# Batched cross-attention in fp32 on one core: one packed input array, a batch's context rows loaded ready-made instead of turned on TensorE

## The diff under test

The host puts x^T, ctx^T and the ctx rows (77 keys, then 13 and 32 of them repeated, 128 rows in all) of a batch side by side in one array, and one DMA a batch brings them in; batch 0 still comes in parts. The rows add 256 KB to a batch's load of 1,178 KB. PE no longer turns ctx, and POOL no longer lays it out. ACT copies the high part of ctx out of SBUF instead of PSUM; its place in the step moves from the front to the end, behind `complete_probs`. The low part of ctx (`low_ctx`) moves from DVE to POOL, behind `normalise`. The freed PSUM bank makes `pT_ps` double. On DVE the order in a step becomes: max, add chunks 0 and 1, reciprocal, both low parts of the probabilities, add chunks 2 and 3.

```diff
@@ -81,8 +81,10 @@
         def semaphore(name):
             return stack.enter_context(nc.semaphore(name))
 
-        x_sb = [sbuf(f"x_sb{s}", [P, T, C, P]) for s in range(UNROLL)]
-        ctxT_sb = [sbuf(f"ctxT_sb{s}", [P, C, K]) for s in range(UNROLL)]
+        packed_sb = [sbuf(f"packed_sb{s}", [P, X + KT + N]) for s in range(UNROLL)]
+        x_sb = [tile[:, 0:X].rearrange("p (t c q) -> p t c q", t=T, c=C) for tile in packed_sb]
+        ctxT_sb = [tile[:, X:X + KT].rearrange("p (c k) -> p c k", c=C) for tile in packed_sb]
+        ctxN_sb = [tile[:, X + KT:X + KT + N] for tile in packed_sb]
         identity = sbuf("identity", [P, P])
         neg_max = [sbuf(f"neg_max{s}", [P, T]) for s in range(2)]
         exps = [sbuf(f"exps{s}", [P, T, K]) for s in range(2)]
...
@@ -90,19 +92,15 @@
         inv_sum = [sbuf(f"inv_sum{s}", [P, T]) for s in range(2)]
 
         probs = [sbuf(f"probs{s}", [P, T, P]) for s in range(2)]
-        ctx_cols = [sbuf(f"ctx_cols{s}", [P, C, P]) for s in range(2)]
-
         pT = [[sbuf(f"pT{s}_{n}", [P, R], F32R) for n in range(2)] for s in range(2)]
         ctx = [[sbuf(f"ctx{s}_{n}", [P, C * P], F32R) for n in range(2)] for s in range(2)]
 
         scores = [psum(f"scores{s}", [P, 512]) for s in range(2)]
-        pT_ps = psum("pT_ps", [P, 512])
-        ctx_ps = psum("ctx_ps", [P, 512])
+        pT_ps = [psum(f"pT_ps{s}", [P, 512]) for s in range(2)]
         context = [psum(f"context{c}", [P, R]) for c in range(C)]
 
-        x_loaded = [semaphore(f"x_loaded{s}") for s in range(UNROLL)]
-        ctx_loaded = [semaphore(f"ctx_loaded{s}") for s in range(UNROLL)]
-        first_loaded = [None] + [semaphore(f"first_loaded{t}") for t in range(1, T)]
+        loaded = [semaphore(f"loaded{s}") for s in range(UNROLL)]
+        first_loaded = [semaphore(f"first_loaded{t}") for t in range(T)]
         stored = [semaphore(f"stored{s}") for s in range(UNROLL)]
         identity_zeroed = semaphore("identity_zeroed")
...
@@ -146,13 +142,14 @@
         @block.sync
         def _(sp):
             def load(b):
-                sp.dma_start(ctxT_sb[b.slot][:], ctxT[b.index]).then_inc(ctx_loaded[b.slot], DMA)
                 if b.offset > 0:
-                    sp.dma_start(x_sb[b.slot][:], xT[b.index]).then_inc(x_loaded[b.slot], DMA)
+                    sp.dma_start(packed_sb[b.slot][:], packed[b.index]).then_inc(loaded[b.slot], DMA)
                     return
 
+                sp.dma_start(packed_sb[0][:, X:X + KT + N], packed[0, :, X:X + KT + N]).then_inc(loaded[0], DMA)
                 for t in range(T):
-                    sp.dma_start(x_sb[0][:, t], xT[0, :, t]).then_inc(first_loaded[t] if t else x_loaded[0], DMA)
+                    part = slice(t * C * P, (t + 1) * C * P)
+                    sp.dma_start(packed_sb[0][:, part], packed[0, :, part]).then_inc(first_loaded[t], DMA)
 
             def store_by_chunk(b):
...
@@ -191,13 +188,6 @@
             pool.wait_ge(identity_zeroed, 1)
             nc.gpsimd.affine_select(out=identity[:], in_=identity[:], compare_op=ALU.not_equal, fill=1.0,
                                     base=0, pattern=[[-1, P]], channel_multiplier=1).then_inc(identity_ready, 1)
-
-            def arrange_ctx(b):
-
-                cols, source = ctx_cols[b.parity], ctxT_sb[b.slot]
-                nc.gpsimd.tensor_copy(cols[:, :, 0:K], source[:])
-                nc.gpsimd.tensor_copy(cols[:, :, K:K + Z], source[:, :, 2 * Q:K])
-                nc.gpsimd.tensor_copy(cols[:, :, 3 * Q:P], source[:, :, 0:Q]).then_inc(ctx_cols_ready, 1)
 
             def wait_for_sums(b):
                 if b.offset >= 2:
@@ -216,60 +206,49 @@
                                                    scale.to_broadcast(list(source.shape)), ALU.mult)
                 last.then_inc(probs_ready, 1)
 
+            def low_ctx(b):
+
+                stack0, stack1 = ctx[b.parity]
+                pool.wait_ge(ctx_high_ready, b.index + 1)
+                nc.gpsimd.tensor_tensor(stack1[0:K, :], ctxN_sb[b.slot][0:K, :], stack0[0:K, :].bitcast(F32),
+                                        ALU.subtract).then_inc(ctx_low_ready, 1)
+
             def step(i, t):
-
-                b = Batch(i, t + 1)
-                pool.wait_ge(ctx_loaded[b.slot], b.round * DMA + DMA)
-                if t >= 1:
-                    pool.wait_ge(ctx_turned, b.index - 1)
                 wait_for_sums(Batch(i, t))
                 normalise(Batch(i, t))
-                arrange_ctx(b)
-
-            pool.wait_ge(ctx_loaded[0], DMA)
-            arrange_ctx(Batch(0, 0))
-            steps(pool, step, end=B - 1)
-            wait_for_sums(Batch(0, B - 1))
-            normalise(Batch(0, B - 1))
+                if t >= 1:
+                    low_ctx(Batch(i, t - 1))
+
+            steps(pool, step, end=B)
+            low_ctx(Batch(0, B - 1))
 
         @block.tensor
         def _(pe):
 
             pe.wait_ge(identity_ready, 1)
 
-            pe.wait_ge(pads_zeroed, 6)
+            pe.wait_ge(pads_zeroed, 4)
 
             def score(b):
-                pe.wait_ge(ctx_loaded[b.slot], b.round * DMA + DMA)
-                pe.wait_ge(x_loaded[b.slot], b.round * DMA + DMA)
+                pe.wait_ge(loaded[b.slot], b.round * DMA + DMA)
                 if b.offset >= 2:
 
                     pe.wait_ge(exps_ready, b.index - 1)
                 for t in range(T):
-                    if b.offset == 0 and t > 0:
+                    if b.offset == 0:
                         pe.wait_ge(first_loaded[t], DMA)
...
-                if b.offset >= 1:
-
-                    pe.wait_ge(ctx_low_ready, b.index)
-                for c in range(C):
-                    last = nc.tensor.transpose(ctx_ps[:, c * P:(c + 1) * P], ctx_cols[b.parity][:, c, :],
-                                               identity[:])
-                last.then_inc(ctx_turned, 1)
-
             def turn_probs(b):
                 pe.wait_ge(probs_ready, b.index + 1)
-                if b.offset >= 1:
-
-                    pe.wait_ge(probs_stacked, b.index)
+                if b.offset >= 2:
+
+                    pe.wait_ge(probs_stacked, b.index - 1)
                 for t in range(T):
-                    last = nc.tensor.transpose(pT_ps[:, t * P:(t + 1) * P], probs[b.parity][:, t, :],
+                    last = nc.tensor.transpose(pT_ps[b.parity][:, t * P:(t + 1) * P], probs[b.parity][:, t, :],
                                                identity[:])
...
@@ -287,8 +266,6 @@
                     last.then_inc(context_ready, 1)
 
             def step(i, t):
-                if t >= 1:
-                    turn_ctx(Batch(i, t - 1))
                 score(Batch(i, t))
                 if t >= 1:
                     turn_probs(Batch(i, t - 1))
@@ -296,7 +273,6 @@
                     attend(Batch(i, t - 2))
 
             steps(pe, step, end=B)
-            turn_ctx(Batch(0, B - 1))
             attend(Batch(0, B - 2))
             turn_probs(Batch(0, B - 1))
...
@@ -309,21 +285,22 @@
 
             def high_ctx(b):
                 stack0, stack1 = ctx[b.parity]
-                act.wait_ge(ctx_turned, b.index + 1)
+                rows = ctxN_sb[b.slot]
+                act.wait_ge(loaded[b.slot], b.round * DMA + DMA)
                 if b.offset >= 2:
 
                     act.wait_ge(context_ready, b.index * C - C)
-                copy(stack0[:], ctx_ps[:])
-                copy(stack1[3 * Q:P, :], ctx_ps[Q:2 * Q, :]).then_inc(ctx_high_ready, 1)
+                copy(stack0[:], rows)
+                copy(stack1[3 * Q:P, :], rows[Q:2 * Q, :]).then_inc(ctx_high_ready, 1)
 
             def high_probs(b):
                 act.wait_ge(probs_turned, b.index + 1)
-                copy(pT[b.parity][1][:], pT_ps[:]).then_inc(probs_high_ready, 1)
+                copy(pT[b.parity][1][:], pT_ps[b.parity][:]).then_inc(probs_high_ready, 1)
 
             def complete_probs(b):
 
                 act.wait_ge(probs_low_ready, b.index + 1)
-                copy(pT[b.parity][0][0:K, :], pT_ps[0:K, :]).then_inc(probs_stacked, 1)
+                copy(pT[b.parity][0][0:K, :], pT_ps[b.parity][0:K, :]).then_inc(probs_stacked, 1)
 
             def exponentiate(b):
 
@@ -338,12 +315,11 @@
                 last.then_inc(exps_ready, 1)
 
             def step(i, t):
-                if t >= 1:
-                    high_ctx(Batch(i, t - 1))
-                    high_probs(Batch(i, t - 1))
                 exponentiate(Batch(i, t))
                 if t >= 1:
+                    high_probs(Batch(i, t - 1))
                     complete_probs(Batch(i, t - 1))
+                    high_ctx(Batch(i, t - 1))
 
             steps(act, step, end=B)
             high_ctx(Batch(0, B - 1))
...
@@ -354,7 +330,7 @@
         def _(dve):
 
             for s in range(2):
-                for tile in (probs[s][:, :, K + Z:3 * Q], ctx_cols[s][:, :, K + Z:3 * Q], ctx[s][1][2 * Q:3 * Q, :].bitcast(F32)):
```

(82 more changed lines are left out.)

## The program it belongs to

```python
x         # (64, 512, 512) float32
ctx_1024  # (64, 77, 512)  float32

def reference(x, ctx_1024):
    scores  = jnp.einsum('brd,bfd->brf', x, ctx_1024)
    weights = jax.nn.softmax(scores, axis=-1)
    context = jnp.einsum('brf,bfd->brd', weights, ctx_1024)
    return x + context
```

## Baseline

| | |
|---|---|
| time, median of 3 runs | 429.15 us (426.16 to 429.31) |
| span of the profiled execution | 423.2 us |
| PE busy | 408.0 us (96%) |
| DVE busy | 344.2 us (81%) |
| ACT busy | 224.9 us (53%) |
| POOL busy | 134.1 us (32%) |
| TensorE clock granted, mean | 0.997 of full |
| DMA, whole span | 144.45 MB, 341 GB/s |
| DMA from 100 to 200 us | 361 GB/s, the 16 engines 0.99 busy |
| DMA from 10 to 15 us (loads only) | 426 GB/s |
| PE transposes of ctx, four of one batch | 0.60 us |
| DVE reciprocal of the row sums | 178 ns |
| DVE low part of ctx, 77x512 | 687 ns |

### One profiled run, no edit

One profiled execution on the slowest core, in us unless ns is written; L12 is line 12 of the kernel. 1 busy time (PEld: TensorE's weight loads), 2 busy tenths in 40 slices (PEclk: granted clock), 3 DMA queues, 4 the chain that ended last, 5 costly groups with the idle time before them and its releaser, 6 DMA issues.

```text
span 423.2 us, 9921 instructions
## 1 busy us (share of the span) xinstructions
PE 408.0 (96%) x3072; PEld 382.4 (90%) x3072; DVE 344.2 (81%) x582; ACT 224.9 (53%) x769; POOL 134.1 (32%) x390
## 2 busy tenths in 40 slices
PE   4999999999999999999999999999999999999991
PEld 4999999999999999999999999999999999999971
DVE  1178888888888888888888888888888898888885
ACT  1265645555555565555555556556455555555651
POOL 1132332333233233233223323323323332332330
PEclk9999999999999999999999999999999999999998
DMA  7997999999999999999999999999999999964438
GB/s 266 418 414 268 387 358 357 366 368 354 349 390 353 352 378 357 354 363 365 357 356 377 353 343 391 354 353 371 361 343 375 366 364 343 385 249 198 186 130 280
DMA packets 32027, 144.45 MB, mean 341 GB/s; under 512 B 3216, under 2 KB 15504, under 8 KB 16016
## 3 DMA queue, kind: packets, MB, share of 16 engines
q1 hardware_dynamic: 32016, 144.32, 93.0%
HBM read 77.20 MB, written 67.11 MB: 341 GB/s over the span
## 4 chain that ended last, share of the span: by engine, by line
PE 96%; DVE 1%; DMA 1%; issue 0%; ACT 0%; DVEq 0%; SPq 0%
PE scores L252 55%; PE context L285 27%; PE pT_ps L272 7%; PE ctx_ps L262 7%; DMA x_sb<-xT 1%; DVE x_sb L364 1%; DVE pT L369 1%; ACT pT L308 0%; DVEq L74 0%; SPq L149 0%; DVE inv_sum L403 0%
## 5 line engine op out<-in xcount | busy, mean ns | idle before, releaser
L252 PE MATMUL scores<-ctxT_sb,x_sb 128*128 128x77 f32 x2048 | 243.1, 278 | 5.8 <-DMA x_sb<-xT 5.8
L252 PEld LDWEIGHTS scores<-ctxT_sb,x_sb 128*128 128x128 f32 x2048 | 240.3, 196 | 5.8 <-issue 5.8
L364 DVE TENSOR_TENSOR x_sb<-context,x_sb 128x512 f32<-128x512 f32 x256 | 170.5, 688 | 29.2 <-PE context L285 25.1
L308 ACT ACTIVATE pT<-pT_ps 128x512 fp32r<-128x512 f32 (+1 forms) x128 | 76.3, 596 | 177.6 <-DVE pT L369 95.6
L215 POOL TENSOR_TENSOR probs<-exps,inv_sum 128x308 f32<-128x308 f32 (+2 forms) x192 | 82.9, 460 | 273.9 <-DVE inv_sum L403 273.9
L285 PE MATMUL context<-pT,ctx 128*128 128x512 f32 x512 | 133.5, 402 | 3.7 <-DVE x_sb L364 3.7
L285 PEld LDWEIGHTS context<-pT,ctx 128*128 128x128 f32 x512 | 91.2, 189 | 20.7 <-issue 4.1
L369 DVE TENSOR_TENSOR pT<-pT_ps,pT 64x512 fp32r<-64x512 f32 (+1 forms) x128 | 88.4, 691 | 5.6 <-ACT pT L308 1.6
L336 ACT ACTIVATE exps<-scores,neg_max 128x77 f32<-128x77 f32 x256 | 79.5, 331 | 11.4 <-DVE neg_max L395 11.4
L308 ACT ACTIVATE ctx<-ctx_ps 128x512 fp32r<-128x512 f32 (+1 forms) x128 | 75.0, 586 | 0.8
L369 DVE TENSOR_TENSOR ctx<-ctx_ps,ctx 77x512 fp32r<-77x512 f32 x64 | 43.9, 687 | 20.4 <-ACT ctx L308 20.4
(11 more groups left out here) (9 smaller groups left out, 2.2 us busy)
## 6 DMA issues: line engine op xcount, KB each, us to landing
x_sb<-xT SPq DMA_DIRECT2D x63, 1024.0 KB, 6.5
outT<-x_sb SPq DMA_DIRECT2D x62, 1024.0 KB, 4.7
ctxT_sb<-ctxT SPq DMA_DIRECT2D x64, 154.0 KB, 4.6
outT<-x_sb SPq DMA_DIRECT2D x8, 256.0 KB, 3.5
x_sb<-xT SPq DMA_DIRECT2D x4, 256.0 KB, 4.8
```

Of the source, the lines that this page charges most:

```text
L252: last = nc.tensor.matmul(tiles(scores[b.parity])[:, t, :], x_sb[b.slot][:, t, c, :], ctxT_sb[b.slot][:, c, :], start=(c == 0), stop=(c == ...
L308: return nc.scalar.activation(out, in_, ACT.Copy)
L364: nc.vector.tensor_tensor(x, context[c][:].rearrange("p (t r) -> p t r", t=T), x, ALU.add).then_inc(chunk_added, 1)
```

## Forecast, written ahead of the run

The prediction took the loop from `attend` to `attend`, 6.77 us through DVE, ACT and POOL, as the bound. It summed 429.15 + 34 (pace) + 0.6 (first load) = 464 us and forecast 463 us, between 449 and 476.

## On the chip

The edit cost 9.6% of the run time.

The changed kernel takes 468.32 us (467.86 to 468.6), the kernel before 429.23 us beside it (426.16 to 429.45): 1.096 times as long, 95% interval 1.091 to 1.102. The profiled execution spans 466.6 us where that of before spanned 423.2 us. The spans differ by 43 us and the medians by 39: a span is 1.8 us shorter than the time of its run (466.6 beside 468.46), so the profiled execution of before took an estimated 425 us (423.2 + 1.8), the lower end of that kernel's runs on record, 425.33 to 429.45 us.

A forecast was written before the change was run, and what follows sets the result against it.

The forecast's parts named there:

- The loop, and its length: From one `attend` to the next, through DVE, ACT and POOL: 0.75 + 3.06 + 1.67 + 1.04 + 0.25 = 6.77 us.
- PE waiting for the low part of ctx in every step: On PE before `attend`: a wait of 1.1 us in every step for `low_ctx` on POOL.
- POOL's subtraction: `low_ctx` on POOL, last in the loop: about 1.04 us for 512 elements at 1.66 ns an element.
- The pace: Time a batch in the steady state: 0.53 us slower than before, 64 x 0.53 = 34 us.
- ACT's three copies: ACT's last copy of the probabilities and two of ctx, in the loop: 1.67 us.
- the stretch on DVE: Add, add at 0.72 us each, reciprocal 0.20, two low parts, in the loop: 3.06 us.
- PE's own work in a step: PE without the four transposes, 0.60 us a batch: 5.64 us where the pace was 6.24.
- the rival: POOL's subtraction and ACT's copies come early, loop under 5.64 us: 38 us gained, 391 us; faster by over 1%: 0.06.
- DMA keep up at 2.52 MB a batch: Loads and stores: 372 GB/s needed; even at 361 a batch takes 6.97 us, mostly absorbed by seven batches of lead.
- the heavier first load: Batch 0's load at the start carries 256 KB more: 0.6 us added.

## Looking back

### Why the prediction was right, and where its terms were off

The main cause of the slowdown, from 429 to 468 us, is a loop that the new order closes. The change moved the making of ctx's high part on ACT to the end of the step, behind the last copy of the probabilities, and the low part to POOL behind that. `attend` of the next batch needs that low part at once. So from one `attend` (the products of probabilities and ctx on PE) to the next everything stands in a row: context to the first add, two adds, reciprocal, two low parts on DVE, three copies on ACT, the subtraction on POOL. That row is 6.83 us long, while PE has only 5.80 us of work in a step. With one edit, ACT's two ctx copies moved back to the front of its step and so made one batch earlier, the changed kernel took 403.4 us instead of 468.3, on the same data and operations. That is also 0.946 times the kernel before, so what the change takes off PE is a gain, and the order of ACT's step alone turned it into a loss.

**The loop, and its length.** Forecast was 6.77 us against 6.24 before, and PE waiting for the low part of ctx in every step. Measured: 6.83 us and that wait in 62 steps, 50.5 us of idle PE in all. With POOL's subtraction done on half the columns the operation took 0.54 us less, the pace went from 6.83 to 6.30 us and the time from 468.3 to 434.5 us, which shows that the operation lies on the loop. The pace is 0.59 us a batch slower than before, not 0.53, and this holds over 60 steps and not 64, as the first and last batches run differently: 60 x 0.59 = 35 us, where 34 were forecast. That the two agree so closely is partly luck.

**Inside the loop three terms were off and nearly cancelled, which was luck.** POOL's subtraction was taken as 1.04 us, from the slope of its operations with a broadcast operand, 1.66 ns an element. It took 1.26 us, 0.22 more. With 256 columns it took 724 ns and with 512 columns 1,262 ns: 2.10 ns an element for two full operands. The two kinds differ in more than the broadcast (multiply or subtract, 128 partitions or 77), and which difference costs the time was not tried. The Trainium skill, "GPSIMD Engine Reference", section "3.1 Elementwise — side-by-side cycle accounting", gives about 2.6 cycles an element for two inputs and calls it the read-port floor; at the 1.2 GHz of its specifications that is an estimate of 2.17 ns. The 2.10 of the subtraction agrees within 4%, the 1.66 with a broadcast operand lies below it.

ACT's three copies took 1.76 us where 1.67 were forecast: the two of ctx took 618 and 627 ns out of SBUF where they took 585 and 587 out of PSUM, 33 and 40 ns more. The Trainium skill, "VectorE: DVE Perf Modes", in the section on the TRN2 errata, lists 52 more fixed cycles for ScalarE from SBUF than from PSUM, at its 1.2 GHz an estimate of 43 ns. The trace roughly agrees.

On the other side the stretch on DVE, forecast as 3.06 us, took 2.82 (206.16 to 208.98). The forecast gave each add 0.72 us. Back to back, the two adds take 1.29 us together, and the reciprocal starts 1.21 us after the first. The trace of before had such a pair:

```profile
204.31 1.29 DVE L364 TENSOR_TENSOR x_sb<-context,x_sb 128x512 f32<-128x512 f32 x2
```

With 0.76 us to the first add and 0.23 for the handovers the measured loop is 0.76 + 2.82 + 1.76 + 1.26 + 0.23 = 6.83 us.

**PE's own work in a step** was put at 5.64 us, by taking off the full 0.60 us that the four transposes of ctx show. With the loop open PE ran without a gap at 5.79 to 5.81 us a batch, so the transposes had cost 0.44 us. The timeline of before explains it:

```profile
208.62 0.60 PE L262 MATMUL ctx_ps<-identity,ctx_cols 128*128 128x128 f32 x4
...
209.06 3.69 PE L252 MATMUL scores<-ctxT_sb,x_sb 128*128 128x77 f32 x32
```

The scores start 0.44 us after the transposes, while the transposes' row ends only at 209.22. Rows of PE overlap, and starts are what may be subtracted. This term bore on the rival, the fast outcome put at 391 us: the kernel with its loop open takes 403. It did not bear on the sum, since PE waited: 1.03 us a step by the starts, where 1.1 were forecast.

**DMA.** The forecast let DMA keep up at 2.52 MB a batch, and it did, at 367 to 369 GB/s. With the rows of ctx loaded only once, 256 KB a batch less, the kernel took 468.93 us at the same pace of 6.83 us.

**Start and end were the missing part.** The forecast added 0.6 us for the heavier first load. That step was wrong: the first product started at 4.92 us instead of 5.84. But the fourth batch's scores start at 30.18 us against 28.10, and from the end of the last scores to the end of the span it is 23.1 us against 17.0. That is 2.1 + 6.1 us. With 35 us from the pace it makes 43 us, the whole difference of the two spans. `attend` of the last batch but one shows most of what the end costs, first in the kernel after, then in the kernel before:

```profile
444.60 2.10 PE L264 MATMUL context<-pT,ctx 128*128 128x512 f32 x8 [0.69 <-POOL ctx L213]
...
451.37 3.78 PE L264 MATMUL context<-pT,ctx 128*128 128x512 f32 x8 [4.67 <-POOL ctx L213]
```

```profile
406.39 2.08 PE L285 MATMUL context<-pT,ctx 128*128 128x512 f32 x8
...
409.79 2.43 PE L285 MATMUL context<-pT,ctx 128*128 128x512 f32 x8 [0.89 <-DVE x_sb L364]
```

The loop runs once more, 6.77 us from one `attend` to the next, but PE has no scores left to fill it and idles 4.67 us of it; before, the same two stood 3.40 us apart. After that wait PE works at a lower clock, and this `attend` and the transposes behind it take longer. The windows over the end of the kernel after and of the kernel before (us, PE, PEld, DVE, ACT, POOL, granted clock, DMA share, GB/s) show the clock, 0.50, which is 1.2 of 2.4 GHz:

```profile
445.00:450.00 5.00, 1.70 (x8) 1.06 (x6) 4.04 (x7) 2.59 (x8) 1.29 (x3) 0.96 0.20 80
450.00:455.00 5.00, 3.63 (x9) 2.75 (x10) 1.38 (x2) 1.25 (x2) 2.53 (x2) 0.50 0.57 228
```

```profile
407.00:412.00 5.00, 4.11 (x19) 2.70 (x18) 4.60 (x9) 3.16 (x12) 1.29 (x3) 1.00 0.32 131
```

Before it fell PE had been busy for 1.70 of the 5 us from 445 to 450. The sum forgot the end: 463 us were forecast, 468 measured, inside the range of 449 to 476. The miss looks smaller than it was: the forecast added to the median of before, 429.15 us, while the pace of 6.24 us came from an execution of about 425 us; these 4 us stood in for half of what start and end cost.

### What to carry to other kernels

When an operation moves in a software pipeline, ask first for which batch its result is needed at that moment, and follow the chain once around from a unit's instruction to its next one; a result that was a step early has slack, and one made last in the step may close a loop longer than any engine's work. Work taken off the busiest engine is a gain only if that loop stays shorter than what is left. And where a chain crosses four engines, try shifting one operation by one batch before speeding any of them up: here the shift gained 65 us, and leaving out half of POOL's operation 34.

### What the runs showed of the hardware

**A DMA share near 1 is no ceiling.** The 16 engines showed 0.99 at 361 GB/s before, 0.98 to 0.99 at 367 to 369 after, 1.00 at 387 (rows loaded once) and 1.01 at 423 (rows loaded every batch) with the loop open. So the share did not tell how much more could be moved. The highest 5 us of loads alone showed 434 GB/s. The Trainium skill, "DMA: Bandwidth & Descriptors", section "Where 436 GB/s comes from", puts the ports' ceiling at 435 GB/s. No window of 5 us that was read here passed it. The same section says that for transfers between HBM and SBUF the HBM side binds, at about 358 GB/s a core. With one core at work it did not bind here: 423 GB/s, loads and stores together, were moved for 100 us, and the measurement decides.

**PE starts at half speed, for a time that differs.** Scores of a batch take about 7 us at first and 3.69 later, though the granted clock reads 1.00 from the start. The kernel before, then the kernel after, where the first row holds two batches:

```profile
5.84 7.08 PE L252 MATMUL scores<-ctxT_sb,x_sb 128*128 128x77 f32 x32 [5.84 <-DMA x_sb<-xT]
...
13.56 6.94 PE L252 MATMUL scores<-ctxT_sb,x_sb 128*128 128x77 f32 x32
...
21.86 3.69 PE L252 MATMUL scores<-ctxT_sb,x_sb 128*128 128x77 f32 x32
```

```profile
4.92 13.91 PE L241 MATMUL scores<-packed_sb 128*128 128x77 f32 x64 [4.92 <-DMA packed_sb<-packed]
...
19.47 6.94 PE L241 MATMUL scores<-packed_sb 128*128 128x77 f32 x32
...
30.18 3.69 PE L241 MATMUL scores<-packed_sb 128*128 128x77 f32 x32
```

It ended by 21.9 us in the kernel before and between 27 and 30 us in the kernel after and in the one with the early copies. What sets that moment was not tried. The third batch's scores alone lose 3.25 us by it in the kernel after, more than the 2.1 us by which its start is behind.
